# A graph-attention kernel's edge stage: the order of a group's z, scores and sums, score tiles, leaky relu and one-hots

## The diff under test

Iteration g now does all four quarters of group g's z, scores and transposes itself, before the sums of group g - 1 (the last quarter's scores come in the middle of these sums); nothing of group g + 1 is begun on TensorE. The scores of step 4q + k land in partitions 32k to 32k + 31, by a 32-column weight that is shifted by 8 columns a quarter. The leaky relu becomes two ScalarE passes, 0.2 z and 0.8 relu(z), and TensorE adds up both in the score sum, so that each step has two score matmuls. The one-hot `selT` is made on VectorE in two wide comparisons, from a row of node numbers that a DMA spreads over all partitions; `sel` is got by transposing it, and is kept as float32, whose upper halves serve as bf16. The weighting of messages goes by quarters in place of steps. The functions that prepare the index tables are changed to fit.

```diff
-        sel = [area.take(G * P, BF16).rearrange("p (s n) -> p s n", s=G) for _ in range(RING)]
         selT = [area.take(G * P, BF16).rearrange("p (s e) -> p s e", s=G) for _ in range(RING)]
-        sel32 = area.take(G * P).rearrange("p (s n) -> p s n", s=G)
+        sel32 = [area.take(G * P).rearrange("p (s n) -> p s n", s=G) for _ in range(RING)]
...
-        z = [area.take(Q * P) for _ in range(2)]
+        z = [[area.take(Q * P) for _ in range(2)] for _ in range(2)]
...
+                wait(sp, mx_picked, g - 2)
+                sp.dma_start(selT[b].rearrange("p s e -> p (s e)"),
+                             node_rows[bass.ds(g * G, G), :].rearrange("s e -> (s e)").partition_broadcast(P)
+                             ).then_inc(nodes_in[b], 16)
                 wait(sp, folded, g * FOLDS + (1 - 3) * FOLDS)
...
+            sel16 = [v.rearrange("p s n -> p (s n)").bitcast(BF16)[:, 1::2].rearrange("p (s n) -> p s n", s=G)
+                     for v in sel32]
+
             def turn_sel(g, b, half):
                 n = g * 2 + half
-                pe.wait_ge(sel_built, g * G + (half + 1) * (G // 2))
-                wait(pe, selT_made, n)
+                pe.wait_ge(selT_made, n + 1)
+                wait(pe, sel32_made, n)
                 for k in range(G // 2):
-                    i = nc.tensor.transpose(t_ps[:, k * P:(k + 1) * P], sel[b][:, half * (G // 2) + k, :],
+                    i = nc.tensor.transpose(t_ps[:, k * P:(k + 1) * P], selT[b][:, half * (G // 2) + k, :],
                                             ident16[:, :])
-                i.then_inc(selT_turned, 1)
+                i.then_inc(sel_turned, 1)
 
             def sum_z(g, r, b, q, tiles):
 
                 n = g * NQ + q
                 hold(pe, gathered[b][q], r * (16 * Q) + 16 * Q, passed)
-                pe.wait_ge(selT_made, g * 2 + (q // 2 + 1))
-                wait(pe, z_rect, n - 1)
+                if q % 2 == 0:
+                    pe.wait_ge(selT_made, g * 2 + (q // 2 + 1))
+                wait(pe, z_parted, 2 * n - 2)
                 for k in range(Q):
                     s = q * Q + k
                     zs = z_ps[q % 2][:, k * P:(k + 1) * P]
                     nc.tensor.matmul(zs, xg[b][:, s, 0:D], ident[:, :], is_transpose=True, start=True, stop=False)
                     for i in range(3):
-                        last_i = nc.tensor.matmul(zs, m["xr3"][:, bass.ds(tiles[s % (G // 2)] + i * D, D)], selT[b][:, s, :],
+                        last_i = nc.tensor.matmul(zs, m["xr3"][:, bass.ds(tiles[s] + i * D, D)], selT[b][:, s, :],
                                                   start=False, stop=(i == 2))
                 last_i.then_inc(z_summed, 1)
 
             def score(g, q):
+
                 n = g * NQ + q
-                pe.wait_ge(z_rect, n + 1)
-                for k in range(Q):
-                    s = q * Q + k
-                    i = nc.tensor.matmul(score_ps[0:G * H, 0:P],
-                                         m["att"][:, G - 1 - s:G - 1 - s + G * H], z[q % 2][:, k * P:(k + 1) * P],
-                                         start=(s == 0), stop=(s == G - 1))
-                i.then_inc(z_scored, 1)
+                pe.wait_ge(z_parted, 2 * n + 2)
+                if q == 0:
+                    wait(pe, scores_kept, g)
+                for part in range(2):
+                    for k in range(Q):
+                        i = nc.tensor.matmul(score_ps[32 * k:32 * (k + 1), 0:P],
+                                             m["att"][:, ATT - Q * R - R * q:ATT - R * q],
+                                             z[q % 2][part][:, k * P:(k + 1) * P],
+                                             start=(part == 0 and q == 0), stop=(part == 1 and q == NQ - 1))
+                i.then_inc(scored, 1)
 
             def weigh(g, b, p):
 
-                pe.wait_ge(messages, g * G + (2 * p + 2))
                 if p % 2 == 0:
-                    pe.wait_ge(sel32_made, g * NQ + (p // 2 + 1))
+                    pe.wait_ge(messages, g * NQ + (p // 2 + 1))
 
                 wait(pe, folded, g * FOLDS + (2 * p - 3) if p >= 3 else (g - 1) * FOLDS + (G - 3 + 2 * p))
                 for s in (2 * p, 2 * p + 1):
-                    i = nc.tensor.matmul(o_ps[(b * (G // 2) + p) % 3][:, (s % 2) * W:(s % 2 + 1) * W], sel32[:, s, :],
-                                         xg[b][:, s, :], start=True, stop=True)
+                    i = nc.tensor.matmul(o_ps[(b * (G // 2) + p) % 3][:, (s % 2) * W:(s % 2 + 1) * W],
+                                         sel32[b][:, s, :], xg[b][:, s, :], start=True, stop=True)
                 i.then_inc(summed, 1)
 
-            def load_tiles(g, r, b, half):
+            def load_tiles(g, r, b):
 
                 hold(pe, control[b], r * CONTROL + CONTROL, passed)
                 _, tiles = nc.values_load_multi_w_load_instructions(
-                    offs[b][0:1, 1 + half * (G // 2):1 + (half + 1) * (G // 2)], engines=(PE,), min_val=0,
+                    offs[b][0:1, 1:SLOT], engines=(PE,), min_val=0,
                     max_val=(TILES - 1) * 3 * D,
                     skip_runtime_bounds_check_because="the tile is held below TILES")
                 return tiles
 
             def body(g, r, b, new=True, old=True, ahead=True):
                 h, c = g - 1, (b + RING - 1) % RING
-                g1, r1, b1 = g + 1, r + (b + 1) // RING, (b + 1) % RING
                 if new:
-                    tiles = load_tiles(g, r, b, 1)
+                    tiles = load_tiles(g, r, b)
+                    sum_z(g, r, b, 0, tiles)
+                    sum_z(g, r, b, 1, tiles)
                 if old:
 
                     pe.wait_ge(last_split, h + 1)
+                    pe.wait_ge(sel32_made, h * 2 + 2)
                     for s in range(G):
-                        cols = slice(s * 3 * (H + 1), (s + 1) * 3 * (H + 1))
-                        i = nc.tensor.matmul(seen_ps[:, cols], sel[c][:, s, :], last3[:, cols],
+                        cols = slice(s * 3 * FIVE, (s + 1) * 3 * FIVE)
+                        i = nc.tensor.matmul(seen_ps[:, cols], sel16[c][:, s, :], last3[:, cols],
                                              start=True, stop=True)
                     i.then_inc(found_made, 1)
                 if new:
+                    score(g, 0)
                     sum_z(g, r, b, 2, tiles)
                     score(g, 1)
-                if ahead:
-                    turn_sel(g1, b1, 0)
+                    turn_sel(g, b, 0)
                 if old:
 
                     pe.wait_ge(scores_kept, h + 1)
                     hold(pe, mx_made, h + 1, passed)
-                    nc.tensor.transpose(scoresT_ps, scores[0:G * H, :], ident[0:G * H, 0:G * H])
+                    nc.tensor.transpose(small_ps[:, 0:P], scores, ident[:, :])
                     for s in range(G):
                         i = nc.tensor.matmul(mx_ps[:, s * 3 * H:(s + 1) * 3 * H], selT[c][:, s, :],
                                              mx3[:, s * 3 * H:(s + 1) * 3 * H], start=True, stop=True)
                     i.then_inc(mx_picked, 1)
                 if new:
                     sum_z(g, r, b, 3, tiles)
-                if ahead:
-                    tiles = load_tiles(g1, r1, b1, 0)
-
+                    score(g, 2)
+                    turn_sel(g, b, 1)
                 for p in range(G // 2):
                     if old:
                         weigh(h, c, p)
-                    if new and p == 1:
-                        score(g, 2)
-                    if ahead and p == 4:
-                        sum_z(g1, r1, b1, 0, tiles)
-                    if new and p == 5:
+                    if new and p == 3:
                         score(g, 3)
-                if ahead:
-                    sum_z(g1, r1, b1, 1, tiles)
                 if new:
                     pe.wait_ge(last_made, g + 1)
-                    nc.tensor.transpose(lastT_ps, last[0:G * (H + 1), :], ident[0:G * (H + 1), 0:G * (H + 1)]
-                                        ).then_inc(last_turned, 1)
...
+            def keep_sel(g, b, half):
+
+                wait(act, summed, (g - 2) * (G // 2))
+                act.wait_ge(sel_turned, g * 2 + (half + 1))
+                nc.scalar.copy(sel32[b][:, half * (G // 2):(half + 1) * (G // 2), :],
+                               t_ps[:, :].rearrange("p (s n) -> p s n", n=P)).then_inc(sel32_made, 1)
+
+            def part_z(g, q):
+
                 n = g * NQ + q
                 act.wait_ge(z_summed, n + 1)
-                wait(act, z_scored, n - 1)
-                nc.scalar.activation(z[q % 2], z_ps[q % 2][:, :], ACT.Copy, scale=SLOPE).then_inc(z_scaled, 1)
-
-            def widen_sel(g, b, q):
-                wait(act, summed, (g - 1) * (G // 2) + 2 * (q + 1))
-                nc.scalar.copy(sel32[:, q * Q:(q + 1) * Q, :], sel[b][:, q * Q:(q + 1) * Q, :]
-                               ).then_inc(sel32_made, 1)
+                wait(act, scored, n - 1)
```

(153 more changed lines are left out.)

93 lines of the change are left out of this document (38 added, 55 removed).

## The program it belongs to

```python
# x: 12500 x 128; 200000 edges, sorted by dst; H = 4 heads of C = 32
def gatv2(x, src, dst, wl, bl, wr, br, att, bias):
    xl = (x @ wl + bl).reshape(N, H, C)
    xr = (x @ wr + br).reshape(N, H, C)
    e = jax.nn.leaky_relu(xl[src] + xr[dst], 0.2)
    alpha = jnp.einsum('ehc,hc->eh', e, att)
    amax = jax.ops.segment_max(alpha, dst, num_segments=N)
    ex = jnp.exp(alpha - amax[dst])
    denom = jax.ops.segment_sum(ex, dst, num_segments=N)
    a = ex / (denom[dst] + 1e-16)
    msg = xl[src] * a[:, :, None]
    return jax.ops.segment_sum(msg, dst, num_segments=N).reshape(N, H * C) + bias

h = gatv2(x, ...c1);  h = layer_norm(h + ffn(h, ...f1), ...ln1)
h = gatv2(h, ...c2);  h = layer_norm(h + ffn(h, ...f2), ...ln2)
out = _layernorm(x + h)
```

## The kernel as it stood

| | before |
|---|---|
| time, median of 3 runs | 5802.34 us (5799.35 to 5807.89) |
| the profiled execution's own time | 5806.81 us |
| its span | 5805.1 us |
| TensorE matmul (PE) busy | 4490.6 us, 77% |
| weight load (PEld) busy | 3815.6 us, 66% |
| VectorE (DVE) busy | 4149.5 us, 71% |
| ScalarE (ACT) busy | 1704.6 us, 29% |
| GpSimd (POOL) busy | 3409.6 us, 59% |
| mean granted TensorE clock | 0.864 |

### One profiled run, no edit

One profiled execution on the slowest core, in us unless ns is written; L12 is line 12 of the kernel. 1 busy time (PEld: TensorE's weight loads), 2 busy tenths in 40 slices (PEclk: granted clock), 3 DMA queues, 4 the chain that ended last, 5 costly groups with the idle time before them and its releaser, 6 DMA issues. The chain is left out here.

```text
span 5805.1 us, 149506 instructions
## 1 busy us (share of the span) xinstructions
PE 4490.6 (77%) x39753; PEld 3815.6 (66%) x39753; DVE 4149.5 (71%) x16990; ACT 1704.6 (29%) x3302; POOL 3409.6 (59%) x3463
## 2 busy tenths in 40 slices
PE   3677778877777777787867777777777777777777
PEld 2566666666666666675656666666666666666655
DVE  7677777777777777776766677777777777777778
ACT  1223322232222222222323222232222232222233
POOL 1666666666666666662347666666666666666421
PEclk9888888888888888888988888888888888888889
DMA  3211111111111111110011111111111111111111
GB/s 107 61 47 46 46 46 45 45 47 46 46 47 46 47 46 46 46 47 21 19 31 52 45 47 46 47 46 46 47 46 46 47 46 46 46 46 47 36 44 51
DMA packets 190113, 269.39 MB, mean 46 GB/s; under 512 B 73102, under 2 KB 132123, under 8 KB 189659
## 3 DMA queue, kind: packets, MB, share of 16 engines
q0 software_dynamic: 108912, 226.44, 15.0%
q1 hardware_dynamic: 80748, 38.94, 2.5%
HBM read 244.96 MB, written 20.14 MB: 46 GB/s over the span
## 5 line engine op out<-in xcount | busy, mean ns | idle before, releaser
L509 POOL DMA_INDIRECT work<-xl_table,work x3328 | 3200.3, 962 | 1732.1 <-issue 872.9
L563 PE MATMUL e_o<-work 128*128 128x132 f32 x6656 | 1245.3, 344 | 610.1 <-DVE work L804 603.2
L563 PEld LDWEIGHTS e_o<-work 128*128 128x128 f32 x6656 | 1073.3, 243 | 735.6 <-DVE sums L798 524.5
L812 DVE TENSOR_TENSOR sums<-sums,e_o 128x132 f32 x3328 | 964.8, 290 | 510.9 <-PE e_o L563 469.0
L541 PE MATMUL e_z<-work,xr 128*128 128x128 bf16 x9984 | 1159.9, 227 | 0.2
L550 PE MATMUL e_scores<-work,att 128*64 128x128 f32 x6656 | 1110.7, 319 | 2.6 <-issue 2.6
L651 ACT ACTIVATE work<-e_z 128x512 f32<-128x512 f32 x832 | 495.0, 595 | 1870.0 <-PE e_z L541 1823.1
L541 PEld LDWEIGHTS e_z<-work,xr 128*128 x9984 | 930.8, 101 | 122.7 <-issue 1.1
L539 PE MATMUL e_z<-ident,work 128*128 128x128 f32 x3328 | 965.1, 290 | 6.2 <-DMA work<-xl_table,work 3.3
L550 PEld LDWEIGHTS e_scores<-work,att 128*64 128x64 f32 x6656 | 876.9, 161 | 118.7 <-issue 55.1
L712 DVE TENSOR_SCALAR work<-iota_row,dloc 128x128 bf16<-128x128 bf16 x3328 | 863.5, 277 | 10.8 <-issue 8.1
(11 more groups left out here) (126 smaller groups left out, 3952.9 us busy)
## 6 DMA issues: line engine op xcount, KB each, us to landing
work<-xl_table,work POOLq DMA_INDIRECT x3328, 2.5
work<-flag_rows SPq DMA_DIRECT2D x1040, 8.0 KB
work<-in_xT SPq DMA_DIRECT2D x14, 448.0 KB, 4.0
xl_table<-work POOLq DMA_DIRECT2D x14, 448.0 KB, 4.0
xl_table<-work SPq DMA_DIRECT2D x14, 448.0 KB, 3.0
work<-in_x SPq DMA_DIRECT2D x14, 448.0 KB, 4.6
out<-work SPq DMA_DIRECT2D x14, 448.0 KB, 3.2
work<-tile_offsets SPq DMA_DIRECT2D x208, 0.1 KB
```

Source lines behind the costliest of these rows:

```text
L509: nc.gpsimd.indirect_dma_start(out=xg[b][:, s, 0:D], out_offset=None, in_=xl_table, in_offset=bass.IndirectOffsetOnAxis(ap=idx[b][:, s:s + ...
L563: i = nc.tensor.matmul(o_ps[(b * (G // 2) + p) % 3][:, (s % 2) * W:(s % 2 + 1) * W], sel32[:, s, :], xg[b][:, s, :], start=True, stop=True)
L812: nc.vector.tensor_tensor(to, to, o_ps[(c * (G // 2) + s // 2) % 3][:, (s % 2) * W:(s % 2 + 1) * W], ALU.add).then_inc(folded, 1)
```

## Expected

The prediction took the bound to move from TensorE to GpSimd's gathers: 20.2 us a group with perhaps 0.3 us of waits, so 20.5 x 208 + 727 = 4990 us, likely between 4900 and 5400.

## Timing with the edit

Run time went down by 3.9%.

The changed kernel takes 5575.86 us (median of four runs, 5575.33 to 5579.1) against 5800.85 us: a ratio of 0.9614, 95% interval 0.9597 to 0.963. It is faster, by 225 us in place of the 811 us that were forecast, and the time lies above the range.

A forecast was written before the change was run, and what follows sets the result against it.

The forecast's parts named there:

- The waits that the change fills: TensorE's waits for weighted messages and split maxima, 4.6 us a group: new group's z and scores fill them, about 1 remains.
- the 19 us that I gave it: TensorE's need per group in the changed kernel if the four neighbouring column strips run at once: about 19 us.
- VectorE leaves the path: VectorE trades one-hot builds and rectifications, 4.1 + 2.9 us a group, for two wide comparisons and no longer bounds the chain.
- Scores: TensorE's score matmuls, 4.4 us a group before; twice as many after, costing 2 to 3 us at once, 8.7 one after another.
- GpSimd's floor: GpSimd's 16 gathers, untouched by the change, take 20.2 us a group and become the bound in the likely case.
- The base: Edge stage before the change: 24.4 us a group, 5075 us for 208 groups, and 727 us for everything else.
- The rival to slower: Strips run one after another and folds hold TensorE up: some 25.5 us a group, 6030 us; slower given 0.06.

## Review

### Why the prediction was right about the way and wrong about the size

**The main cause.** Before, TensorE idled 4.3 us a group for two products of VectorE, the weighted messages and the split of the last running maxima. After, it idles 4.3 us a group ahead of the new group's first z, for its own register loads: the change reads all 16 tile offsets at the head of an iteration, where TensorE has no matmul left to run. So what filling the waits won went to the loads. What remained as gain is 1.1 us a group of 23.89: TensorE's busy time fell by 2.0 us (19.0 to 17.0), and other short waits and gaps grew by 0.9 us. The largest part of the fall is the scores, 5.3 us a group before (55.5 us in 250 us) and 2.7 us after (29.7 us). With one load in place of 16 (the xr of steps in a later tile left out) the gap fell to 0.9 us and the kernel took 5227 us, 349 us less than the changed kernel.

**The waits that the change fills.** The prediction said that z and scores of the new group would go into TensorE's waits and leave about 1 us of 4.6. This step failed. The two waits did go, entirely; the loads, which had stood in two halves of eight, one ahead of the wait for the last values and one ahead of the wait for messages, were moved together to a place with no wait to cover them. The diff shows the single `load_tiles`; I gave it no price, since no row counts register loads as busy. The trace before had the price all the same: VectorE idled 3.0 us a group with "issue" as the cause at its own load of 17 offsets (L784 below), 0.18 us each. On TensorE it is 0.23 us each. The Trainium skill ("Runtime: NRT & Kernel Launch", Instruction fetch mechanics) puts the load of one register, there from HBM, at about 200 ns, even in bulk; both figures here, for loads from SBUF, lie beside it.

Nor were the two old waits alike. The one for the messages came in every group. The one for the split (L586) was 3.2 us in one group of three, in which VectorE had idled 2.8 us ahead of its first step (L747), and 0.6 us in the others; an average over groups hid that. From the kernel before, the waits from 1500 to 1750 us and the timeline of two groups:

```profile
...
DVE work L784 <- issue: 33.4, 11, 3.0
...
```

```profile
...
1495.45 0.56 PE L586 MATMUL e_small<-work 128*128 128x15 bf16 x16 [0.63 <-DVE work L750]
...
1519.52 0.50 DVE L747 CAST work<-e_small 128x80 bf16<-128x80 f32 x1 [2.81 <-issue]
...
1521.53 0.60 PE L586 MATMUL e_small<-work 128*128 128x15 bf16 x16 [3.33 <-DVE work L750]
...
```

**The clock.** I counted TensorE's work at one price. After the gap of 4.6 us the granted clock stands at half (1.2 GHz), and the first z quarter and a half runs at 0.53 us for a step's four matmuls in place of 0.28 us; z's bf16 matmuls took 263 ns on average where they took 227 before. This gave back part of what the scores saved, but it doesn't explain the miss: from 500 to 2250 us the mean clock was 0.86 before and 0.85 after, and TensorE's work of 17.0 us stayed below the 19 us that I gave it. With one load in place of 16 the clock there was 0.92, so part of the 349 us is the clock's. With the loads spread over the four quarters the idle time shrank to 2.8 us a group, but TensorE worked 9.3 us of a group at half clock in place of 3.3, and the kernel took 5784 us, 208 us more than with the loads in one lump.

**VectorE leaves the path.** Right for the changed kernel, but by a step that the prediction left out and that the diff as printed doesn't show: its own load of 17 offsets moved from ahead of the picked maxima to ahead of the picked last values, where z of the new group runs on TensorE. With that load put back alone the changed kernel took 6131 us, and with it moved alone in the old order 6043 us, both slower than the kernel before (one run each). The order and the move pay only together. VectorE comes back once TensorE's loads are gone: with one load in place of 16, TensorE waited 1.7 us a group for the split maxima, behind VectorE's load.

**Scores.** Right for the new ones: they cost 4 x 0.65 = 2.6 us a group, in the 2 to 3 us that I gave if the strips run at once. They do: with three quarters written to a single strip, the same eight matmuls took 1.95 us, and the kernel 6029 us, more than before the change. The 4.4 us that I took for the old scores were too low: it was 4 times one quick quarter (1.09 us), where the whole stretch has 5.3 us a group. The Trainium skill ("TensorE: Matmul & The Clock Gate", Why this matters for your kernels) says that narrow matmuls placed in distinct column groups run at the same time, with a factor of 2.38 for three of 32 columns that stream 512; here, with 128 streamed, the factor is 3.0 for four.

**GpSimd's floor.** Right as a floor, wrong as the bound. The changed kernel's gathers still wait for TensorE's sums, 441.3 us over 208 groups or 2.1 us each. With one register load in place of 16, layer 1 takes 20.56 us a group and GpSimd waits nowhere longer than its own 0.3 us; the floor was put at 20.2 us. Layer 2 takes 21.8 us: VectorE idles some 3.2 us once in three groups there, and these groups take 24.5 us, the others 20.6 us.

**The base.** The length of a group in the kernel before was mis-sized: 24.4 us, by counting folds in a stretch of 250 us, where 23.89 us is what a once-a-group transpose gives over a whole layer. So 4969 us and not 5075 us lay in the groups, and the rest was 833 us and not 727 us, which alone makes the forecast about 106 us too low. So of the 586 us between forecast and result, 349 us go with the register loads, about 106 us are the base, and some 125 us (32 groups, 3.9 us longer each) are the groups of layer 2 in which VectorE idles, which show once the loads are gone.

**The rival to slower.** A slower kernel, with the strips one after another and TensorE held up by the folds, did not come about: the strips ran together, and waits for the folds were only 39.2 us over 77 groups, 0.5 us a group.

### What to carry to other kernels

Register loads are not work in the profile, yet they have a price per value; when a change moves them, look at what covers them in the old place and in the new, and when an idle time marked "issue" stands ahead of an instruction with a register offset, test whether it is theirs. Not each one is: ahead of the picks of the maxima, "issue" stood for a wait for VectorE. A reordering that removes one wait pays only as far as nothing else that the old wait covered comes into the open. Before the times of a group are summed, take its length from an instruction that comes once a group, from the first to the last.

### What the runs showed of the hardware

Four gaps of 0.4 to 1.8 us went with a lower clock than one of 4.6 us, and cost more: TensorE worked at a granted clock of 0.50 to 0.54 for 9.3 us of a group in the first case and at 0.50 for 3.3 us in the second, where the rest of the low stretch fell into the gap itself, and the mean was 0.806 against 0.858. The opposite showed too: with 3.9 us more score work a group, all in one strip, the mean clock rose to 0.886, and only 2.25 us of it came out as time.
